# Local attention of a fused kernel: its first two units project queries and keys into four and two PSUM banks instead of one

### What does this kernel compute?

```python
h = shift_token(x)
q, k, v = split(h @ wqkv)              # 128 -> 3 x 512, to 8 heads of 64
q = l2norm(q) * qs;  k = l2norm(k) * ksc
q, k = rotary_xpos(q, k)
o = local_attention(q, k, v)           # windows of 64, each sees itself and the one before
x = x + o @ wo
h = layernorm(shift_token(x))
a, g = split(h @ w1 + b1)
x = x + (a * gelu(g)) @ w2 + b2
```

### What does the change do?

`FIRST_QK` names the bank of each piece of units 0 and 1, and `qk_bank` gives it to `project1`, `square` and `rotate`. Unit 0 uses banks 4, 7, 2, 3, and its projections no longer wait for `rotate`. Unit 1 uses banks 4, 7, 4, 7: its pieces wait for `rotate` of (0,0), (0,1), (1,0) and (1,1), and (1,2) for the copy of unit 0's first values out of bank 4. From unit 2 on nothing is changed. In `rotate`, two waits of VectorE for its own earlier `norm_floor` are new.

```diff
+FIRST_QK = {0: (4, 7, 2, 3), 1: (4, 7, 4, 7)}
...
+        def qk_bank(m, i):
+
+            return bank(FIRST_QK[m][i] if isinstance(m, int) and m in FIRST_QK else 4)
+
...
-                act.activation(sq1[i % 2], bank(4), ACT.Square).then_inc(f_sq, 1)
+                act.activation(sq1[i % 2], qk_bank(m, i), ACT.Square).then_inc(f_sq, 1)
...
-                if later(m * 4 + i):
+                if isinstance(m, int) and m in FIRST_QK:
+                    if m == 1:
+                        pe.wait_ge(f_rot, (1, 2, 5, 6)[i])
+                    if m == 1 and i == 2:
+                        pe.wait_ge(f_v, 1)
+                else:
                     pe.wait_ge(f_rot, m * 4 + i)
-                if i == 1 and later(m):
-                    pe.wait_ge(f_v, m * 2 - 1)
+                    if i == 1:
+                        pe.wait_ge(f_v, m * 2 - 1)
                 j, t = 1 - i // 2, i % 2
-                pe.matmul(bank(4), hT[s][:, t * P:(t + 1) * P], wqkv1[:, j * INNER:(j + 1) * INNER],
+                pe.matmul(qk_bank(m, i), hT[s][:, t * P:(t + 1) * P], wqkv1[:, j * INNER:(j + 1) * INNER],
                           start=True, stop=True).then_inc(f_qk, 1)
...
                 dve.wait_ge(f_sq, m * 4 + i + 1)
+                if isinstance(m, int) and m == 1 and i % 2 == 0:
+                    dve.wait_ge(f_ss, 1 + i // 2)
...
-                src = o3(bank(4))
+                src = o3(qk_bank(m, i))
```

### What does the profiler show before the change?

One profiled execution on the slowest core, in us unless ns is written; L12 is line 12 of the kernel. 1 busy time (PEld: TensorE's weight loads), 2 busy tenths in 40 slices (PEclk: granted clock), 3 DMA queues, 4 the chain that ended last, 5 costly groups with the idle time before them and its releaser, 6 DMA issues.

```text
span 989.1 us, 22041 instructions
## 1 busy us (share of the span) xinstructions
PE 814.3 (82%) x6408; PEld 597.8 (60%) x6408; DVE 655.6 (66%) x1977; ACT 591.5 (60%) x1784; POOL 526.9 (53%) x606
## 2 busy tenths in 40 slices
PE   3699999999998864883663579999799999999874
PEld 2467777777768863772550246666576666666563
DVE  4277777777775755443672467888678888887453
ACT  2188887878771002662441268888788878877640
POOL 3164444444443664335842677777767777776210
PEclk9999999999999955996795699999999999999895
DMA  7443344433420071331100000000000000000000
GB/s 156 170 162 146 143 151 153 150 143 146 154 83 2 28 250 54 100 95 54 46 14 11 1 1 1 2 2 2 33 11 0 16 16 0 1 1 2 13 11 22
DMA packets 62301, 62.90 MB, mean 64 GB/s; under 512 B 13995, under 2 KB 50334, under 8 KB 62110
## 3 DMA queue, kind: packets, MB, share of 16 engines
q1 hardware_dynamic: 60190, 57.95, 17.6%
q0 software_dynamic: 2048, 4.20, 1.5%
HBM read 17.55 MB, written 23.00 MB: 41 GB/s over the span
## 4 chain that ended last, share of the span: by engine, by line
PE 62%; DVE 9%; issue 8%; ACT 7%; POOL 7%; SPq 3%; DMA 2%; DVEq 1%; POOLq 1%; ACTq 0%
PE psum L1379 6%; PE psum L1116 6%; PE psum L1139 5%; PE psum L1160 5%; PE psum L1149 5%; PE psum L1129 4%; PE psum L1437 4%; PE psum L1499 4%; PE psum L1393 3%; ACT scratch L1018 3%; POOL big L732 3%; PE psum L1459 3%; PE psum L1284 3%; PE psum L1293 2%; PE psum L1448 2%
## 5 line engine op out<-in xcount | busy, mean ns | idle before, releaser
L642 POOL TENSOR_TENSOR scratch<-scratch 128x256 f32<-128x256 f32 (+1 forms) x128 | 105.7, 826 | 151.2 <-DVE scratch L1607 146.6
L1018 ACT ACTIVATE scratch<-psum,scratch 128x128 f32<-128x128 f32 x256 | 113.8, 459 | 47.9 <-DVE scratch L1944 46.1
L873 ACT ACTIVATE scratch<-psum,scratch 128x256 f32<-128x256 f32 x256 | 117.7, 472 | 8.3 <-DVE scratch L1625 8.0
L775 POOL TENSOR_TENSOR big<-big 128x512 f32<-128x512 f32 x64 | 81.2, 1268 | 77.8 <-DVE big L1925 77.8
L784 POOL TENSOR_TENSOR scratch<-scratch,mhalf 128x16 f32<-128x16 f32 x32 | 93.0, 2906 | 19.1 <-DVE scratch L1931 19.1
L1379 PE MATMUL psum<-wqkv,scratch 128*128 128x512 f32 x128 | 74.1, 663 | 19.4 <-DVE big L1925 14.6
L1916 DVE TENSOR_REDUCE scratch<-big 128x8 f32<-128x512 f32 x64 | 43.7, 683 | 61.8 <-ACT big L992 61.7
L1116 PE MATMUL psum<-scratch 128*128 128x256 f32 x256 | 67.9, 389 | 8.2 <-DMA scratch<-xT 7.1
L863 ACT ACTIVATE scratch<-psum,scratch 128x256 f32<-128x256 f32 x64 | 30.3, 473 | 63.8 <-PE psum L1116 63.7
L992 ACT ACTIVATE big<-psum 128x512 f32<-128x512 f32 x64 | 38.5, 602 | 47.0 <-PE psum L1379 47.0
L1139 PE MATMUL psum<-scratch 64*128 64x128 f32 (+1 forms) x512 | 60.0, 354 | 1.1 <-ACT scratch L873 1.1
(11 more groups left out here) (271 smaller groups left out, 2223.8 us busy)
## 6 DMA issues: line engine op xcount, KB each, us to landing
routed_in<-zfill SPq DMA_DIRECT2D x64, 256.0 KB, 2.2
scratch<-w_qkv SPq DMA_DIRECT2D x64, 193.0 KB, 2.2
scratch<-xT SPq DMA_DIRECT2D x64, 128.0 KB, 2.1
scratch<-routed_in SPq DMA_DIRECT2D x47, 64.0 KB, 1.8
routed_out<-scratch SPq DMA_DIRECT2D x47, 64.0 KB, 1.7
big<-in_L_ffn_W SPq DMA_DIRECT2D x1, 2048.0 KB, 9.0
wqkv<-in_L_ffn_wqkv SPq DMA_DIRECT2D x2, 512.0 KB
big<-in_L_ffn_b SPq DMA_DIRECT2D x1, 1024.0 KB, 13.0
```

What stands on the lines that cost most here:

```text
L642: pool.tensor_tensor(y, y, rs[s][:, t, :].unsqueeze(2).to_broadcast([P, 2, n]), ALU.mult).then_inc(b_p, 1)
L775: pool.tensor_tensor(qk[s][t][:, j * INNER:(j + 1) * INNER], t1[i % 2], t2[i % 2], ALU.add).then_inc(f_add, 1)
L873: last = act.activation(pr[s][:, t, h, :], scores_of(s)[:, h, t * S:(t + 1) * S], ACT.Exp, bias=nb[s][:, 2 * t + h:2 * t + h + 1], accum_o ...
L1018: last = act.activation(p1[k][:, h, t, :], bank(h)[:, t * P:(t + 1) * P], ACT.Exp, bias=nb1[k][:, h, t:t + 1], scale=rq8[s][:, t, 2 * a + ...
```

### How long did it take before?

| what | value |
|---|---|
| median of three runs | 990.14 us (989.78 to 991.21) |
| the profiled execution | 990.84 us, of which its span is 989.1 us |
| busy: PE, DVE, ACT, POOL | 82%, 66%, 60%, 53% of the span |
| mean granted TensorE clock | 0.916 |
| the last block's first transpose | 530.05 us into the span |
| first projection of unit 0, 1, 2, 3 | 531.74, 550.76, 571.74, 594.72 us |
| last projection of unit 15 | 906.39 us |

### Faster or slower?

The kernel now needs 0.91% less time.

The changed kernel takes 982.33 us, the median of six runs (978.29 to 984.26); the kernel before, run beside it, 990.82 (989.78 to 992.02). The ratio is 0.9909, with an interval of [0.9887, 0.9931]: faster by 0.9%, 8.5 us between the medians. The forecast was 982.8, in a range from 979 to 987. The profiled execution is the longest of the six: 984.26, of which the span is 982.5.

A forecast was written before the change was run, and what follows sets the result against it. TensorE's wait for the single bank was taken to bound the first stretch. Gains of 6.3 us up to unit 0's values and 1.0 to unit 2 made 7.3: 990.14 − 7.3 = 982.8 us, range 979 to 987.

The forecast's parts named there:

- signs of being wrong: Unit 2 later than 568, unit 15's last projection not about 7 us ahead of 906.39, or clock at 0.50 beyond 560.
- (0,1) at once, (0,2) behind `turn_x`: Unit 0's projections: (0,1) runs from 533.61 instead of 536.45; (0,2), behind `turn_x`, starts at 538.76 instead of 541.19.
- The rotation of (1,0) held by GpSimd's inverse norm: Ahead of unit 0's values: it waits for GpSimd's add behind the 2.93 us norm; values start 6.3 us earlier.
- The wait of 0.99 ahead of (1,2): Between unit 0's values and unit 2: the wait for the rotation of (1,1) goes, 1.0 us gained.
- Values to unit 2: From unit 0's values to unit 2, 16.18 us before: 1.0 us shorter, with the same clock relative to the values.
- the unknown cost: TensorE's clock: taken as the same relative to the values; if low until unit 2, 3.5 us lost, 986.3 us.
- GpSimd's second norm holds by 1.0 us: Ahead of unit 2: GpSimd's second inverse norm ends at 556.0, VectorE needs it at 557.0.
- From there every step as long as before: From unit 2, expected near 564.4, to the end: every step keeps its length.
- the fourth rival: While the pipeline fills, units 2 to 3: clock stays low, 15.4 us more there, 1001.7 us in all; chance 0.04.
- All waits go: Rival, up to unit 2: all 14.08 us of bank waits go, time 976 to 977 us; chance 0.04.
- The bound of a better clock at the end: Last groups of the program: should another timing keep the clock up, some 4 us won, 978.8 us; chance 0.06.

The follow-up runs named there:

- e3: The changed kernel with GpSimd's add of (0,2) moved ahead of the inverse norm of unit 0's keys, in that step alone: 977.09 us.
- e2: The changed kernel with unit 1 keeping banks 4 and 7 and unit 0 back on bank 4 alone with its waits: 987.62 us.
- e5: The kernel before (one bank) with unread products added on TensorE at the barrier and behind projections to keep its clock up: 982.16 us.
- e6: The changed kernel with unread products on TensorE: nine at the barrier, three behind (0,1), six behind (1,0): 978.93 us.
- e4: The changed kernel with the values of unit 0's first half in bank 6, no longer waiting for the rotation of (1,0): 980.01 us.
- e8: The changed kernel with two pairs of unread products, ahead of unit 2 and behind unit 0's first transpose of probabilities: 976.60 us.
- e10: The changed kernel with e7's order and the unread products of e6 (three behind (1,0) in place of six), e8 and e9: 971.92 us.
- e7: e3 with GpSimd's add of (1,0) also moved behind the inverse norm of unit 0's queries: 980.41 us.
- e9: The changed kernel with unread products in the last unit's feed-forward, behind the shift and each group of the hidden layer: 975.39 us.

### Why was the prediction right, and where it was off?

**The total** was right, 982.33 against 982.8, but two of its terms were too small and a loss behind them was missed, so part of the agreement is luck. Between the two profiled executions: +1.56 ahead of the block, −6.79 up to the values, −2.81 to unit 2, +1.57 to unit 3, −0.13 to the end and +0.02 around the span, together −6.58. The medians lie 8.5 apart, since the profiled execution of the change is its longest; in the two repeats they lie 7.9 and 7.3 apart, for a forecast of 7.3. None of the signs of being wrong came: unit 2 starts at 563.70, ahead of 568, the clock rose at 553.8, and the last projection of unit 15 starts at 899.96, 6.4 us ahead of 906.39 (8.0 when counted from the first projection).

**(0,1) at once, (0,2) behind `turn_x`**: right. (0,2) starts at 6.68 after the first projection, forecast 7.02; `turn_x` started as forecast, and took 0.44 us at the upper level in place of 0.64. That four banks give two pairs and not four in a row is seen in the trace.

**The rotation of (1,0) held by GpSimd's inverse norm**: right. VectorE waited 1.83 us for the add, and e3, which takes the norm from ahead of it, starts the values 1.5 us earlier. The term was 6.3 us and measured 6.79. The forecast let the clock stay at 0.50 here; it was 0.68 on the mean. So (0,2) came 0.34 us earlier than forecast and the inverse norm 0.73, of which 0.23 were lost again between the norm and the values.

**The wait of 0.99 ahead of (1,2)**: right, it is gone, in the change and in e2 alone.

**Values to unit 2**: the term that was mis-sized. "I take the same clock relative to the values" gave 1.0 us; it measured 2.81. The wait of 0.99 went. Beyond it, the clock rose 3.5 us after the values instead of 4.7, so that (1,1) took 1.02 us where it had taken 1.61, and it did not fall again before unit 2, as it had from 563.7 to 567.1 in the kernel before, so that (1,2) took 1.02 us where it had taken 1.80. The text had bounded the clock only on the side of a loss here. How the gain divides between this term and the one before it changes with the clock: in the repeats the values lead by 7.47 and 7.45 us and the way to unit 2 gives 2.10 and 2.05, but the sum at unit 2 is 9.57 and 9.50, as in the first profile (9.60).

**The clock, "the unknown cost"**: here the prediction missed a part of the mechanism. It counted the gain as waits that go and the clock as something beside them, while the low clock was itself part of what the single bank cost. e5 gains 7.1 us at unit 2 with every bank wait in place, and with the clock kept up the banks are worth 3.6 us there (e5 against e6).

**GpSimd's second norm holds by 1.0 us**: right, with 0.77. e3 and e4 used that margin up, and unit 2 stood still.

**"From there every step as long as before"**: wrong by 1.57 us in this profile (and by 0.64 the other way in the two repeats). While the pipeline fills up to unit 3, the granted clock was 0.86 in place of 0.93 (the earlier trace rows shows 0.94 for a nearby window). It is the swing of the fourth rival, at a tenth of its price. In the two profiles with unread products there (e8, e10) the clock stays at 1.00, and the repeats of the change (22.34 and 22.33 us at 0.92) show that the loss need not come at all. The Trainium skill, TensorE: Matmul & The Clock Gate, section "A second HAM failure mode: psum-queue depth-cycling", tells of such a swing behind short pauses. The trace agrees on the swing: the clock falls to 0.50 behind pauses of 2.32 and 2.15 us, and at 577.4 in the kernel before, behind one of 2.14.

**All waits go**: they did not. Unit 2 came 9.6 us earlier, and not 14.08. In e3, e4 and e6 GpSimd's queue keeps the rest; e7, which shortens that queue, brings unit 2 to 29.31, and e10, with the clock kept up as well, to 28.25. The Trainium skill, Perfetto Trace Analysis, section "Matmuls", says that independent groups of matmuls should go round through different banks, so that emptying one overlaps the next group. The trace agrees that the bank was waited for, and shows that GpSimd's queue came next.

**The bound of a better clock at the end**, some 4 us: e9 makes it and gains 3.9. In the change itself it did not come in the profile.

### What carries over to other kernels?

When a buffer is what is waited for, follow each step that the freed engine reaches next through the queues of the other engines, in their order; here one instruction of 2.9 us on GpSimd, far from the banks, decided how much of four banks could be had. Where the granted clock stays low beside short waits, as it did here (0.50 with waits of 2.2 to 2.8 us), a wait costs more than its own length: one bank with the clock kept up gained 7.1 of the 9.6 us, without a single bank more. So test the two cures apart and together before the gain is put down to one of them. Such a kernel's profile must be read at the events that the edit can move, since the part behind them differed here by up to 3 us from one profile to the next with no cause in the edit.

### What did the hardware show that was not expected?

VectorE's two small instructions behind the inverse norm (128x16, 0.17 us each in e7) took 1.23 and 0.63 us in e3, e4 and e6, where GpSimd's add and copy ran at the same time. In the rows of e4 above, the first ends at 552.43 + 1.23 = 553.66, GpSimd's add at 552.36 + 1.27 = 553.63; the second at 554.20, the copy at 554.17. So it looks as if VectorE did not run slower but stood until GpSimd's instruction was done. The Trainium skill, SBUF — State Buffer, section "Who interferes with whom", says that GpSimd and VectorE share a pair of ports, that some VectorE instructions need it, and that whoever comes first holds it for a whole instruction while the other stands still. The trace agrees, with these two pairs of ends 0.03 us apart; it also shows GpSimd, which came first here, unharmed (1.27 us, and 1.26 to 1.28 elsewhere).

The granted clock differs from one execution to the next, in places where TensorE has short pauses: one and the same code between units 2 and 3 took 24.55, 22.34, 22.33 and 24.56 us (the change, its repeats, and e9), and the last groups of the program came at 1.5 or 2.9 us each. The four runs of e8 lie within 0.9 us, those of the change within 6.0, 5.2 and 2.7 in its three measurements; whether the unread products are what made them so even was not tried.
